# Attention, handover and experts of a gated block in one program block, with the handover done by chunk

## The diff under test

The three blocks become one, in which each engine goes from attention to the experts without a common stop. The shared expert's weights are loaded and split once, during the last iteration, and stay in place for units 0 to 6; only routed units and the last one stream weights, in six pieces of 1024 columns through three buffers, where there were eight of 768 through four. The handover is done by chunk: rows, residual and normalisation of chunks 0 to 2 lie between the last gate steps, the rest between the first 16 steps of the experts (a unit has eight steps), logits and routing after that. Units 0 to 6 read their columns straight from the attention's slot tiles. The shared results are added to x as each unit ends. The reciprocal row sums are turned by one transpose, stored to DRAM, and read back by four broadcasting DMAs. The scatter of the rows is issued in one run.

```diff
-PIECE = 768
+PIECE = 1024
...
+PER = PIECES // 3
...
-RAW = 4
+RAW = 3
...
         g.place, g.semaphores, g.tiny = place, semaphores, tiny
+        g.attention = Store()
         prepare(nc, a, g)
-        attention(nc, g)
+        shared_weights(nc, a, g)
         handover(nc, a, g)
+        attention(nc, g)
         experts(nc, a, out, g)
+        with nc.Block() as block:
+            @block.sync
+            def _(sp):
+                g.attention.sync(sp)
+                g.shared.load_down(sp)
+                g.hand.load(sp)
+                g.experts.sync(sp)
+            @block.tensor
+            def _(pe):
+                g.attention.tensor(pe)
+                g.experts.tensor(pe)
+            @block.scalar
+            def _(act):
...
-        def spread_rinv(c, it):
-            pe.wait_ge(rdiag_done, it * NC + c + 1)
-            if c >= 2:
-                pe.wait_ge(rinv_done, it * NC + c - 1)
-            nc.tensor.matmul(quad0[:, 3 - c % 2, :], ones[:], r_diag[:, c].rearrange("p a b -> p (a b)"),
-                             start=True, stop=True).then_inc(rspread_pe, 1)
+        def turn_rinv(it):
+            pe.wait_ge(rinv_known, it + 1)
+            nc.tensor.transpose(quad0[0:NT, 3, 0:P], rinv_col[:], g.ident[:]).then_inc(rturn_pe, 1)
...
+            if it == FINAL and q in (2, 4, 6):
+                hand.rows(pe, q // 2 - 1)
+            if it == FINAL and q == 6:
+                hand.turn(pe, 0)
...
-                if t == 9:
-                    spread_rinv(0, it)
-                    spread_rinv(1, it)
-                if t == 11:
-                    spread_rinv(2, it)
-                    spread_rinv(3, it)
-            pe.wait_ge(rinv_done, it * NC + NC)
+                if t == 7:
+                    turn_rinv(it)
...
-        def rinv_copy(c, it):
-            act.wait_ge(rspread_pe, it * NC + c + 1)
-            nc.scalar.activation(racc[:, c % 2, c // 2, :], quad0[:, 3 - c % 2, :], ACT.Copy
-                                 ).then_inc(rinv_done, 1)
+        def rinv_copy(it):
+            act.wait_ge(rturn_pe, it + 1)
+            if it:
+                act.wait_ge(rinv_stored, it * 16)
+            nc.scalar.activation(rinv_rows[:], quad0[0:NT, 3, 0:P], ACT.Copy).then_inc(rinv_turned, 1)
...
+                if t == 8:
+                    rinv_copy(it)
+                if it == FINAL and t in (9, 11):
+                    shared.high(act, (t - 9) // 2)
...
+                if it == FINAL and t in (5, 9):
+                    shared.high(act, 2 + t // 9)
...
+                if it == FINAL and q in (1, 2):
+                    shared.high(act, 3 + q)
+                if it == FINAL and q == 6:
+                    hand.high_columns(act, 0)
...
-            nc.vector.reciprocal(rinv_col[:], rsum[:])
-            dve.drain()
-            for c in range(NC):
-                diagonal(nc, g, r_diag[:, c], rinv_col[:, c * TPC:(c + 1) * TPC], TPC).then_inc(rdiag_done, 1)
+            nc.vector.reciprocal(rinv_col[:], rsum[:]).then_inc(rinv_known, 1)
         def u_sums(c, it):
-            dve.wait_ge(rinv_done, it * NC + c + 1)
+            dve.wait_ge(rinv_here[c], 16 * (it + 1))
...
+        def after_gate(q):
+            if q in (1, 2):
+                shared.low(dve, 3 + q)
+            if q == 2:
+                hand.residual(dve, 0)
+            if q == 3:
+                hand.moments(dve, 0)
+                hand.variance(dve, 0, TPC)
+            if q == 4:
+                hand.residual(dve, 1)
+                hand.root_guess(dve, 0, TPC)
+                hand.root_steps(dve, 0, TPC, 3)
+            if q == 5:
+                hand.normalise(dve, 0)
+                hand.moments(dve, 1)
+            if q == 6:
+                hand.residual(dve, 2)
+                hand.low_columns(dve, 0)
...
-                if t == 8:
+                if t == 6:
                     rinv(it)
-            u_sums(0, it)
-            u_sums(1, it)
+                if it == FINAL and t in (10, 12):
+                    shared.low(dve, (t - 10) // 2)
             for t in range(MT):
                 low_part(t, 3, it)
-                if t == 7:
-                    u_sums(2, it)
+                if t in (0, 3, 7):
+                    u_sums((0, 3, 7).index(t), it)
...
+    def sync(sp):
+        for it in range(ITERS):
+            if it == FINAL:
+                shared.load_up(sp)
+            sp.wait_ge(rinv_turned, it + 1)
+            for c in range(NC):
+                if it:
+                    sp.wait_ge(rinv_here[c], 16 * it)
+            sp.dma_start(rinv_dram.rearrange("(t p) -> t p", p=P), rinv_rows[:]).then_inc(rinv_stored, 16)
+            sp.wait_ge(rinv_stored, 16 * (it + 1))
+            for c in range(NC):
+                sp.dma_start(racc[:, c % 2, c // 2, :], rinv_dram[chunk(c)].partition_broadcast(P)
+                             ).then_inc(rinv_here[c], 16)
...
+def shared_weights(nc, a, g):
+    def load(sp, first, last, loaded):
+        for i in range(first, last):
+            sp.dma_start(piece(raw, i), a["w"][0, :, i * PIECE:(i + 1) * PIECE]).then_inc(loaded, 16)
+    def load_up(sp):
+        sp.wait_ge(g.attention.drained, ITERS * 2 * MT)
+        load(sp, 0, 2 * PER, up_loaded)
+    def load_down(sp):
+        sp.wait_ge(g.attention.pair_pe, ITERS * NC * MT)
+        load(sp, 2 * PER, PIECES, down_loaded)
+    def high(act, i):
+        if i < 2 * PER:
+            act.wait_ge(up_loaded, 16 * 2 * PER)
+        else:
+            act.wait_ge(down_loaded, 16 * PER)
+        nc.scalar.activation(piece(g.w_hi, i), piece(raw, i), ACT.Copy).then_inc(hi_done, 1)
+    def low(dve, i):
+        dve.wait_ge(hi_done, i + 1)
+        nc.vector.tensor_tensor(piece(g.w_lo, i), piece(raw, i), piece(g.w_hi, i).bitcast(F32),
+                                ALU.subtract).then_inc(shared.lo_done, 1)
...
 def handover(nc, a, g):
+    def rows(pe, c):
+        pe.wait_ge(att.h_done, (ITERS - 1) * NC * DH + DH * (c + 1))
+        if c == 0:
+            pe.wait_ge(att.u_done, ITERS * NC)
+        if c == 2:
+            pe.wait_ge(hand.x1_done, 1)
+        bank = flat(rows_bank(c))
+        for i in range(TPC):
+            for e in range(DH):
+                ins = nc.tensor.transpose(bank[:, i * D + e * P:i * D + (e + 1) * P],
+                                          att.h_new[:, c % 2, e, i * P:(i + 1) * P], g.ident[:])
+        ins.then_inc(hand.rows_pe, 1)
+    def residual(dve, c):
+        dve.wait_ge(ld_x[c], 16)
+        dve.wait_ge(hand.rows_pe, c + 1)
+        nc.vector.scalar_tensor_tensor(flat(x1_chunk(c)), flat(rows_bank(c)), g.tg_x[:], flat(x1_chunk(c)),
+                                       ALU.mult, ALU.add).then_inc(hand.x1_done, 1)
+    def moments(dve, c):
+        dve.drain()
+        for t in range(c * TPC, (c + 1) * TPC):
+            nc.vector.bn_stats(stats[:, t, :], x1_tiles(t, t + 1)[:, 0, :])
+    def variance(dve, first, last):
+        dve.drain()
+        for t in range(first, last):
+            nc.vector.bn_aggr(g.mean_var[:, t, :], stats[:, t, :])
+        dve.drain()
+        nc.vector.tensor_scalar(g.nx[:, first:last], g.mean_var[:, first:last, 1], EPS_LN, None, ALU.add)
...
+    def normalise(dve, c):
+        for t in range(c * TPC, (c + 1) * TPC):
+            ins = nc.vector.tensor_scalar(g.xn[:, t, :], x1_tiles(t, t + 1)[:, 0, :], g.mean_var[:, t, 0:1],
+                                          g.ny[:, t:t + 1], ALU.subtract, ALU.mult)
+        ins.then_inc(hand.norm_done, 1)
+    def turn(pe, c):
+        pe.wait_ge(hand.norm_done, c + 1)
+        if c == 0:
+            pe.wait_ge(hand.x1_done, 2)
+        elif c == 1:
+            pe.wait_ge(hand.x1_done, NC)
+        else:
+            pe.wait_ge(hand.lo_done, c)
+        for e in range(DH):
+            for i in range(TPC):
+                ins = nc.tensor.transpose(cols_bank(c)[:, e, i * P:(i + 1) * P],
+                                          g.xn[:, c * TPC + i, e * P:(e + 1) * P], g.ident[:])
+        ins.then_inc(hand.cols_pe, 1)
+    def high_columns(act, c):
+        act.wait_ge(hand.cols_pe, c + 1)
+        nc.scalar.activation(g.h_hi[:, :, c * CW:(c + 1) * CW], cols_bank(c), ACT.Copy).then_inc(hand.hi_done, 1)
+    def low_columns(dve, c):
+        dve.wait_ge(hand.hi_done, c + 1)
+        cols = slice(c * CW, (c + 1) * CW)
+        nc.vector.tensor_tensor(g.h_lo[:, :, cols], cols_bank(c), g.h_hi[:, :, cols].bitcast(F32), ALU.subtract
+                                ).then_inc(hand.lo_done, 1)
+    def logits(pe, c):
+        pe.wait_ge(hand.lo_done, NC)
+        for t in range(c * TPC, (c + 1) * TPC):
+            ts = slice(t * P, (t + 1) * P)
+            for e in range(DH):
+                nc.tensor.matmul(logits_of[:, t, :], g.h_hi[:, e, ts], g.rw[:, e, :], start=(e == 0), stop=False)
+                ins = nc.tensor.matmul(logits_of[:, t, 0:8], g.h_lo[:, e, ts], g.rw[:, e, 0:8], start=False,
+                                       stop=(e == DH - 1))
```

(326 more changed lines are left out.)

1530 lines of the change are left out of this document (592 added, 938 removed).

## The computation

```python
# attention: slots = layernorm(x); k, v from 1601 context rows
for _ in range(3):
    q = rmsnorm(slots) @ Wq.T
    attn = softmax(q @ k.T * SCALE, axis=slots)             # over the slots
    attn = attn / (attn.sum(over context) + 1e-6)           # the row sums
    slots = gru_cell(attn @ v, slots)
x = x + tanh(g_xattn) * slots
# experts, on layernorm(x)
h = layernorm(x)
out = swiglu(h, shared)
vals, idx = top_k(softmax(h @ router.T), 2); vals /= vals.sum() + 1e-9
out += sum over e of combine[:, e] * swiglu(h, routed[e])
x = x + tanh(g_ffn) * out
```

## The kernel as it stood

| | |
|---|---|
| median of 3 runs | 1383.92 us (1382.39 to 1385.2) |
| profiled execution | 1385.14 us, span 1383.3 us |
| TensorE matmul (PE) busy | 1295.2 us (94%) |
| VectorE (DVE) busy | 972.1 us (70%) |
| ScalarE (ACT) busy | 758.5 us (55%) |
| GpSimd (POOL) busy | 209.0 us (15%) |
| mean granted TensorE clock | 0.966 of full speed |

### One profiled run, no edit

One profiled execution on the slowest core, in us unless ns is written; L12 is line 12 of the kernel. 1 busy time (PEld: TensorE's weight loads), 2 busy tenths in 40 slices (PEclk: granted clock), 3 DMA queues, 4 the chain that ended last, 5 costly groups with the idle time before them and its releaser, 6 DMA issues. The chain is left out here.

```text
span 1383.3 us, 22612 instructions
## 1 busy us (share of the span) xinstructions
PE 1295.2 (94%) x7828; PEld 1140.9 (82%) x7828; DVE 972.1 (70%) x1816; ACT 758.5 (55%) x1267; POOL 209.0 (15%) x196
## 2 busy tenths in 40 slices
PE   3799999999999999999999488999999999999993
PEld 3578777887877887787788478999999999999993
DVE  6647765667776566777545757887777777777776
ACT  4446644336664333766422254767666677676660
POOL 3200003510000430000152402700000000000036
PEclk9889999999999999999999589999999999999997
DMA  9100000000000000000000445967776776677656
GB/s 310 34 1 1 1 1 0 1 1 1 0 1 0 1 1 1 0 1 1 0 0 1 152 149 163 309 211 218 205 207 209 207 208 207 207 207 206 205 174 205
DMA packets 79222, 138.64 MB, mean 100 GB/s; under 512 B 7662, under 2 KB 45871, under 8 KB 79151
## 3 DMA queue, kind: packets, MB, share of 16 engines
q1 hardware_dynamic: 74942, 129.33, 31.0%
q0 software_dynamic: 3072, 8.39, 1.8%
q10 hardware_dynamic: 1136, 0.02, 0.0%
HBM read 115.95 MB, written 21.76 MB: 100 GB/s over the span
## 5 line engine op out<-in xcount | busy, mean ns | idle before, releaser
L93 PE MATMUL quad<-x_hi,w_hi 128*128 128x256 f32 x960 | 275.8, 287 | 7.3 <-DVE hid L1486 3.7
L95 PE MATMUL quad<-x_lo,w_hi 128*128 128x256 f32 x960 | 272.4, 284 | 0.0
L94 PE MATMUL quad<-x_hi,w_lo 128*128 128x256 f32 x960 | 272.3, 284 | 0.0
L991 DVE TENSOR_TENSOR w_lo<-w_raw,w_hi 128x768 fp32r<-128x768 f32 x232 | 221.3, 954 | 12.5 <-ACT w_hi L987 12.1
L987 ACT ACTIVATE w_hi<-w_raw 128x768 fp32r<-128x768 f32 x240 | 201.5, 840 | 19.9 <-DMA w_raw<-in_w 19.6
L93 PEld LDWEIGHTS quad<-x_hi,w_hi 128*128 128x128 f32 x960 | 184.8, 193 | 9.5 <-DVE hid L1486 5.3
L94 PEld LDWEIGHTS quad<-x_hi,w_lo 128*128 128x128 f32 x960 | 184.9, 193 | 0.0
L95 PEld LDWEIGHTS quad<-x_lo,w_hi 128*128 128x128 f32 x960 | 184.7, 192 | 0.0
L1427 ACT ACTIVATE act_g<-quad 128x256 f32<-128x256 f32 x240 | 92.1, 384 | 158.5 <-PE quad L95 158.3
L1486 DVE TENSOR_TENSOR hid<-act_g,quad 128x256 f32<-128x256 f32 x240 | 100.8, 420 | 107.5 <-PE quad L95 105.7
L822 DVE TENSOR_TENSOR ring_lo<-E,ring_hi 128x512 fp32r<-128x512 f32 (+1 forms) x156 | 106.6, 722 | 45.1 <-ACT ring_hi L704 45.1
(11 more groups left out here) (238 smaller groups left out, 2608.9 us busy)
## 6 DMA issues: line engine op xcount, KB each, us to landing
w_raw<-in_w SPq DMA_DIRECT2D x240, 384.0 KB, 3.8
expert_out<-y_rows SPq DMA_DIRECT2D x29, 256.0 KB, 2.3
ex_rows<-expert_in SPq DMA_DIRECT2D x28, 256.0 KB, 4.5
expert_in<-zeros SPq DMA_DIRECT2D x2, 2816.0 KB, 21.3
x_rows<-in_x SPq DMA_DIRECT2D x4, 512.0 KB, 5.7
x<-in_x SPq DMA_DIRECT2D x4, 512.0 KB, 5.6
expert_in<-xn SPq DMA_DIRECT2D x8, 256.0 KB, 2.5
out<-x SPq DMA_DIRECT2D x16, 128.0 KB, 2.6
```

The source lines that it names most:

```text
L93: nc.tensor.matmul(dst, w_hi, m_hi, start=start, stop=False)
L94: nc.tensor.matmul(dst, w_lo, m_hi, start=False, stop=False)
L95: return nc.tensor.matmul(dst, w_hi, m_lo, start=False, stop=stop)
L991: ops.tensor_tensor(g.w_lo[w][:, cols], raw, g.w_hi[w][:, cols].bitcast(F32), ALU.subtract).then_inc(g.w_split[k], 1)
```

## Timing with the edit

Faster: a run takes 4.3% less time than it did.

| | before | after |
|---|---|---|
| median of 4 executions | 1384.35 us (1382.39 to 1385.2) | 1325.36 us (1322.44 to 1327.02) |
| profiled execution, span | 1385.14 us, 1383.3 us | 1327.02 us, 1325.3 us |
| TensorE matmul busy | 1295.2 us | 1260.5 us |
| granted clock, mean | 0.966 | 0.974 |

The ratio is 0.9574 (95% interval 0.9554 to 0.9593): 59.0 us less. Times are medians of executions in the fast state; one of the four executions with unit 0 held back took 4398.73 us and is left out.

What follows compares the result with a forecast made beforehand. It took dependences, not throughput, to bound the kernel where the change acts, and TensorE the units after. Terms -49 + 16 - 2 - 7 + 8 - 4 = -38 us, taken as -44: 1340 us, range 1326 to 1354.

Steps and rivals of the forecast that it cites:

- Main cause: Between last gate matmul and expert block: unit 0 follows the last gates at once, so some 49 us go.
- What comes back on TensorE: On TensorE: 64 transposes, 7 us, and 64 narrow logit matmuls, 9 us, return; together 16 us.
- New waits: Second gate bank freed late after gate 7, about 4 us; first routed weights waiting for unit 5, about 4 us.
- Early units: In the early units: weight splitting beside the routing arithmetic goes, worth some 4 us.
- Spreads of the reciprocals: On TensorE: twelve 128x512 spreads of the reciprocals go, put at 7 us, an estimate.
- their replacement by DMA: Reciprocals' DMA round trip: has several pair steps to land in and should stay hidden; no cost given.
- The strongest rival: Routed units: larger weight pieces arrive late for ScalarE, 2 us or more each, 46 us, about 1390 us; slower 0.04.
- the further 6 us: Early units: some upside from starting at full clock, taking the forecast from -38 to -44 us.
- row transposes of five shared units: On TensorE in five shared units: their row transposes go, 5 x 0.44 = 2 us.

## Afterwards

### Why the forecast had the right cause and too small a gain

**Main cause, as forecast.** The kernel became 59.0 us faster mainly because the experts' first unit follows the last gates at once. Before, 50.1 us lay between them, with VectorE normalising and TensorE idle for whole stretches at a granted clock of 0.50. After, the gap is closed and the clock stays at 1.0 there. With unit 0 made to wait for the handover of all chunks, and everything else of the change kept, the kernel took 1350.4 us: 25.0 us of the gain went, and 27.0 us lay open again. The other 23 us of the old gap are what the changed kernel hides between the gate steps, or does without, and the logits, which it does inside the units; that share was read from the two traces and not tried by itself.

**What comes back on TensorE: right.** The prediction put 16 us for the 64 transposes and 64 logit matmuls that move between the gate steps and into the units. In the trace eight transposes take 0.87 us, 7.0 us in all, and the logits take 1.79 us for each of four chunks, 7.2 us: 14.1 us.

**New waits: right in sum, not in their places.** About 8 us were expected: 4 where unit 0 needs a gate bank (a part of TensorE's output memory that VectorE must first empty), 4 where unit 7 must wait for the first routed weights, because unit 5 has to leave their place. The trace shows 2.1 us in the gates and 4.3 us at unit 7, and there the clock fell to 1.2 GHz for 16 matmuls at 0.21 us in place of 0.12, 1.5 us more. The chain that ended last shows a cause of the wait at unit 7 that the prediction did not name: the loads of its weights began at 874.6 us, when unit 5 had left the place, but the last two of the six pieces stood in SyncE's queue behind the load of its rows, which waited until 885.9 us for GpSimd's scatter to land. The expected 4 us at the gate bank in unit 0 did not come: VectorE had its first product done before the moments, and TensorE ran eight row transposes meanwhile.

**Early units: the step that failed most among those in the sum.** The prediction gave 4 us for not splitting weights beside the routing arithmetic. With the shared weights kept in the old kernel, and nothing else changed, the time fell by 9.5 us, to 1374.72 us. The chain of the old kernel shows a part that was overlooked: ScalarE's split of a piece waited 5.5 us for its DMA, and the gate activation stood behind it in the same queue. How much of the 9.5 us is this wait was not tried by itself.

**Spreads of the reciprocals: right mechanism, wrong size.** The prediction took 7 us for twelve spreads, which it raised from 12 x 0.39 us, the record length of an fp32r matmul. The trace of the kernel before has rows of the spreads themselves, two overlapping records of 0.59 us for each. By the starts around them one costs 0.86 us. With the spreads put back alone the changed kernel took 1335.89 us, 10.5 us more. That their replacement by DMA would stay hidden was right: VectorE waited 0.9 us for it in all.

**Shorter units: not foreseen, and the largest miss.** The prediction took the routed units as fixed at 17.7 us and had no term for them. They take 17.36 and 17.46 us in the changed kernel. Moving the upper tiles by 448 bytes, so that they start at multiples of 512 bytes from the base again, gave back 17.71 us and 1334.13 us, 8.8 us more. This gain is a side effect of the new memory layout and has nothing to do with the overlap.

**The strongest rival did not happen.** It said that weight pieces of 1024 columns in three buffers would come late and stretch each routed unit by 2 us, to about 1390 us (within 0.5% of the kernel before, so about the same time and not a slower kernel). ScalarE does wait for weights in the changed kernel, and VectorE behind it, as the idle time ahead of the splits shows (us, times), above the window of the steady units (columns as in the windows of the result):

```profile
DMA w_raw<-in_w: 40.8, 41
```

```profile
911.00:1270.00 359.00, 359.00 (x3054) 359.00 (x3053) 283.05 (x474) 252.10 (x495) 0.00 (x0) 1.00 0.67 210
```

TensorE does not: it is busy for all 359 us, its units are of even length, and shorter than before. VectorE is busy for 79% of this stretch and ScalarE for 70%, and the lateness stays inside their slack.

**The sum.** The prediction's terms gave -38 us and it took -44 us, range 1326 to 1354 us; the further 6 us, for early units at full clock, came from no row. With what was measured the terms read -50.1 (the gap) + 14.1 (what comes back) - 2.2 (row transposes of five shared units at 0.44 us) + 7.9 (new waits) - 9.5 (early units) - 10.5 (spreads) - 8.8 (shorter units) = -59.1 us, against -59.0 us measured. The differences to the prediction are 8.8 us for the pitch, 5.5 us for the early units and 3.5 us for the spreads; any one of the three right would have put the time within the range. The last three terms are differences between medians of different kernels, and each is uncertain by some 3 us or more (by the ratios to the kernel before they read 11.5, 9.3 and 7.3 us), so that the sum comes within 0.1 us is luck.

### What to carry to other kernels

Where two stages of one engine's work are parted by a chain on another engine, do the chain by chunk under the last steps of the one stage and the first steps of the other: here the gap closed, and the clock stayed up. Cost what leaves a saturated engine by its own rows, type and all, and look in the queues beside it for an instruction that waits for a DMA ahead of one that the saturated engine needs. Read costs from starts: the length of overlapping records is not the cost of one. After a change of memory layout compare the pitch of the unchanged matmuls too.

### What the runs showed of the hardware

The start-to-start time of fp32r matmuls of 256 columns depends on where their tiles lie. A unit of the same 144 matmuls took 17.71 us with the weight and hidden tiles at multiples of 512 bytes from the base, and 17.36 to 17.46 us with some of them 64 bytes beyond, at a granted clock of 1.0 in both. The Trainium skill, "TensorE: Matmul & The Clock Gate", section "Step-by-step: what each phase is for", says that TensorE reads SBUF, the on-chip memory that holds the tiles, through two independent ports, one for the moving operand and one for the weights. No run here tells the two apart: which operand's place sets the pitch, and why, is open.

In the changed kernel a wait of 2.3 us on TensorE, behind shorter ones of 1.3, 0.4 and 0.3 us, was followed by a granted clock of 0.71 over 895 to 900 us, with matmuls 0.21 us apart until 900.4 us. So these gaps cost some 1.5 us beyond their own length. With the upper tiles moved, the waits at the same place were 1.7 us and less, and the granted clock was 1.00 from 890 to 905 us.
